# Six stretches between the large stages of an audio tower on one core: fused, split, moved

**Profile.** The page is one execution under the profiler, slowest core; times in us unless marked ns, Lnnn a source line. Parts: engine busy times, 40 slices in busy tenths (PEclk is TensorE's granted clock), DMA queues, the critical chain, the costliest instruction groups (busy, mean ns, idle before and its releaser), DMA issues. The chain is left out here.

```text
span 2278.9 us, 36311 instructions
## 1 busy us (share of the span) xinstructions
PE 1683.8 (74%) x12222; PEld 1362.8 (60%) x12238; DVE 1253.7 (55%) x2614; ACT 1053.5 (46%) x2190; POOL 416.9 (18%) x551
## 2 busy tenths in 40 slices
PE   3699969958824499876499676664984798489995
PEld 2366658646613255565499444443773697479995
DVE  6488853351167799968423659997217211633223
ACT  4578743323335588864122248873422354422221
POOL 0342100007710000001242100000000332034431
PEclk9799969879965699987799887775996799789998
DMA  4200010216530000003465100000004553357775
GB/s 86 75 20 20 22 27 3 66 37 177 168 114 1 6 6 6 3 2 87 150 226 183 66 4 8 7 3 1 13 8 127 156 185 124 115 176 225 221 214 193
DMA packets 137248, 189.86 MB, mean 83 GB/s; under 512 B 51661, under 2 KB 111213, under 8 KB 137069
## 3 DMA queue, kind: packets, MB, share of 16 engines
q1 hardware_dynamic: 116289, 146.91, 21.1%
q0 software_dynamic: 15360, 36.72, 5.6%
q10 hardware_dynamic: 5420, 3.91, 0.7%
HBM read 150.21 MB, written 33.68 MB: 81 GB/s over the span
## 5 line engine op out<-in xcount | busy, mean ns | idle before, releaser
L1014 DVE TENSOR_TENSOR 36_l3f_mlp_hidden<-36_l3f_mlp_gate,36_l3f_mlp_first 128x512 f32<-128x512 f32 x51 | 35.1, 688 | 172.5 <-ACT 36_l3f_mlp_gate L992 105.2
L907 PE MATMUL 36_l3f_mlp_first<-36_l3f_mlp_xT,36_l3f_mlp_w 128*128 128x128 f32 x816 | 100.6, 277 | 0.0
L907 PEld LDWEIGHTS 36_l3f_mlp_first<-36_l3f_mlp_xT,36_l3f_mlp_w 128*128 128x128 f32 x816 | 96.4, 194 | 0.0
L1309 PE MATMUL 2_performer_p_u<-perf_proj,2_performer_yT 128*87 128x512 f32 (+1 forms) x204 | 84.5, 554 | 7.3 <-DVE 2_performer_arg L1470 6.2
L992 ACT ACTIVATE 36_l3f_mlp_gate<-36_l3f_mlp_first 128x512 f32<-128x512 f32 x51 | 30.5, 597 | 115.2 <-PE 36_l3f_mlp_first L912 115.2
L1030 DVE TENSOR_SCALAR 9_l0f_mlp_y<-9_l0f_mlp_second,l0f_routing_weight 128x192 f32<-128x192 f32 x51 | 21.3, 418 | 112.2 <-DMA l0f_results<-9_l0f_mlp_y,l0f_routing_put 81.2
L1028 DVE TENSOR_TENSOR 32_l3a_mlp_y<-32_l3a_mlp_second,l3a_experts_b_rows 128x192 f32<-128x192 f32 x29 | 10.4, 358 | 130.2 <-issue 95.6
L921 PE MATMUL 36_l3f_mlp_second<-l3f_experts_w,36_l3f_mlp_hidden 128*128 x408 | 79.9, 339 | 0.0
L2671 ACT ACTIVATE l1a_p<-14_pla_f,l1a_recip 128x87 int16<-128x87 f32 x272 | 71.7, 353 | 9.2 <-DVE l1a_recip L2746 9.2
L988 ACT ACTIVATE 32_l3a_mlp_hidden<-32_l3a_mlp_first,l3a_experts_b_cols 128x128 f32<-128x128 f32 x174 | 48.1, 375 | 60.1 <-PE 32_l3a_mlp_first L912 59.9
L1014 DVE TENSOR_TENSOR 22_l1f_mlp_hidden<-22_l1f_mlp_gate,22_l1f_mlp_first 128x512 f32<-128x512 f32 x29 | 20.0, 688 | 99.7 <-ACT 22_l1f_mlp_gate L992 99.7
(11 more groups left out here) (933 smaller groups left out, 4948.4 us busy)
## 6 DMA issues: line engine op xcount, KB each, us to landing
36_l3f_mlp_w<-in_L_ffn_w_dram SPq DMA_DIRECT2D x51, 768.0 KB
22_l1f_mlp_w<-in_L_ffn_w_dram SPq DMA_DIRECT2D x29, 768.0 KB, 5.0
32_l3a_mlp_w<-in_L_attn_W_dram SPq DMA_DIRECT2D x29, 576.0 KB, 3.9
9_l0f_mlp_w<-in_L_ffn_down_w_dram SPq DMA_DIRECT2D x51, 192.0 KB
l3a_experts_w<-in_L_attn_W_dram SPq DMA_DIRECT2D x8, 576.0 KB, 8.3
l1a_blocks<-l1a_qkb SPq DMA_DIRECT2D x192, 5.4 KB, 1.8
l1f_experts_w<-in_L_ffn_w_dram SPq DMA_DIRECT2D x8, 384.0 KB, 6.2
l2a_blocks<-l2a_qkb SPq DMA_DIRECT2D x192, 5.4 KB, 1.8
```

The source lines that it names most:

```text
L907: nc.tensor.matmul(to(t + a * PAIRS), of[:, t + a * PAIRS, :], at[:, 0, :], start=(t == 0), stop=True, skip_group_check=True)
L1014: v.tensor_tensor(hidden[j % 2][:], gate[j % 2][:], first[j % 2][1][:, 0, 0:HT, :], ALU.mult).then_inc(hidden_done, 1)
L1309: ins = t.matmul(p_u[:, k, 0:(EIGHT - h) * M], yT[b % 2][:, k, :], proj[:, h:EIGHT, :].rearrange("p h m -> p (h m)"), start=True, stop=True)
```

**Old kernel.**

- median of 3 runs: 2284.58 us (2279.36 to 2289.71)
- profiled execution: 2280.63 us, span 2278.9 us
- PE busy (TensorE matmul): 1683.8 us (74%)
- DVE busy (VectorE): 1253.7 us (55%)
- ACT busy (ScalarE): 1053.5 us (46%)
- POOL busy (GpSimd): 416.9 us (18%)
- mean granted TensorE clock: 0.851

**Computes.**

```python
h = _L0_tok_ref(x, ...)                      # keep 87 of 125 tokens
# layer 0 attention, first part
q_p, k_p = features(qkv, is_query=True), features(qkv, is_query=False)
x = x + einsum(q_p, ctx, d_inv)              # performer
h2 = _layernorm(x, ln2_g, ln2_b)             # then an MLP
# layer 0 feed-forward, end
return _layer_norm(x + moe_out, gamma, beta) # then h + ..., and _layernorm for layer 1
# layer 1 attention
q, k, v = (quant(heads(qlinear(hidden_states, W, b))) for W, b in ...)
probs = pla_softmax(scores)                  # ends in quant(): a maximum over all of it
ctx = quant(einsum(probs, v))
return qlinear(ctx, Wo, bo)
# layer 2 attention
o = einsum(log_int_softmax(attn), v)
o = fq_act(o, s_a2)                          # clip(round(o / s), -128, 127) * s
o = o @ fq_weight(w_proj, sw_proj).T + b_proj
return fq_act(o, s_a3)
```

**Modification.**

- `l2a_close_stage` replaces the two stages at the third attention's end. It works in groups of four batches and pieces of 256 tokens: clip and cast on VectorE, transpose and project on TensorE with the output channels on partitions, scale, bias and round on ScalarE in one pass, clip on VectorE, transpose back, add to `H`, statistics.
- `l0f_tail_stage` computes its norm factors for 12 and 10 tiles apart, and puts other VectorE work between their small operations.
- The performer moves each batch from SBUF to its tiles in SBUF, without HBM, and takes the last tile's statistics alone.
- In the second attention, the clearing of the head blocks moves one stage up, three stages around the maximum of the softmax become one, TensorE multiplies by the identity 32 times at the end of the softmax stage and 14 times in the merged stage (results unread), and the close takes the statistics of a tile one tile later and adds the bias in pairs of tiles.
- In the third attention's front, the clearing waits for six transposes.

```diff
+def l2a_close_stage(kit, H, stats, CX, WP, out_cols, scale):
+    GROUP, EVEN_ROWS = 4, 88
+    SPAN = 2 * TP
+    PIECES = TN // 2
...
+        def _(pe):
+            def turn(g): ...
+            def project(q):
+                if q >= 2:
+                    pe.wait_ge(rounded, q - 1)
+                at = slice(q * SPAN, q * SPAN + wide(q))
+                for h in range(HALVES):
+                    for k in range(HALVES):
+                        ins = nc.tensor.matmul(p_o[q % 2][:, h, 0:wide(q)], WP[:, k, h * KP:(h + 1) * KP], CT[:, k, at],
+                                               start=(k == 0), stop=(k == 1))
+                ins.then_inc(projected, 1)
+            def turn_back(q):
+                pe.wait_ge(limited_ready, q + 1)
+                if q >= 2:
+                    pe.wait_ge(added, 2 * (q - 1))
...
+            turn(0)
+            for g in range(GROUPS):
+                if g + 1 < GROUPS:
+                    turn(g + 1)
+                pe.wait_ge(evacuated, g + 1)
+                for q in pieces_of(g):
+                    project(q)
+                    if q >= 1:
+                        turn_back(q - 1)
+            turn_back(PIECES - 1)
...
+            def scale_up(q):
+                act.wait_ge(projected, q + 1)
+                if q >= 2:
+                    act.wait_ge(limited_ready, q - 1)
+                for h in range(HALVES):
+                    ins = nc.scalar.activation(whole[q % 2][:, h, 0:wide(q)], p_o[q % 2][:, h, 0:wide(q)], ACT.Identity,
+                                               bias=out_cols[:, 1, h:h + 1], scale=out_cols[:, 0, h:h + 1])
...
+            def stage_group(g):
+                if g >= 2:
+                    dve.wait_ge(turned_done, g - 1)
+                v.tensor_scalar(slot[g % 2][:], CX[:, g * GROUP:(g + 1) * GROUP, :], -128.0, 127.0, ALU.max,
+                                ALU.min).then_inc(staged, 1)
+            def limit(q):
+                dve.wait_ge(rounded, q + 1)
+                if q >= 2:
+                    dve.wait_ge(back_done, q - 1)
+                v.tensor_scalar(limited[q % 2][:, :, 0:wide(q)], whole[q % 2][:, :, 0:wide(q)], -128.0, 127.0, ALU.max,
+                                ALU.min).then_inc(limited_ready, 1)
+            def add(q):
+                dve.wait_ge(back_done, q + 1)
+                for i in range(2 * q, 2 * q + 2):
+                    n = rows_of(i)
+                    v.scalar_tensor_tensor(H[0:n, i, :], back[q % 2][0:n, i % 2, 0:D], scale[0:n, :], H[0:n, i, :], ALU.mult,
+                                           ALU.add).then_inc(added, 1)
+                for i in range(2 * q, 2 * q + 2):
+                    dve.wait_ge(added, i + 1)
+                    v.bn_stats(stats[:, i, :], H[:, i, :]).then_inc(stats_done, 1)
...
 # l0f_tail_stage, VectorE
-            find_factors(0)
-            for q, (a, z) in enumerate(PARTS):
-                dve.wait_ge(applied, q + 1)
-                link(v.tensor_tensor(X[:, a:z, :], X[:, a:z, :], across(gb[:, 0, :], 1, z - a), ALU.mult))
...
-            find_factors(1)
+            for q in range(2):
+                for _ in sum_up(q):
+                    pass
+            find_factors(0, 0, sum_up(2))
+            for _ in sum_up(3):
+                pass
+            find_factors(0, 1, join(0))
+            for _ in join(1):
+                pass
+            find_factors(1, 0, join(2))
+            for _ in join(3):
+                pass
+            find_factors(1, 1, iter(()))
 # performer_stage, SyncE
                     sp.wait_ge(added, b + 1)
-                    sp.dma_start(rows[b * NT:(b + 1) * NT], X1[:, b, :]).then_inc(kept, 16)
-                    if b % PREP == PREP - 1:
-                        sp.wait_ge(kept, 16 * (b + 1))
...
-                        sp.dma_start(X2[:, a:z, :], rows[a * TP:z * TP].rearrange("(i p) d -> p i d", p=TP))\
-                            .then_inc(part[q], 16)
+                    for i, p, t, n in pieces(b):
+                        sp.dma_start(X2[p:p + n, i, :], X1[t:t + n, b, :]).then_inc(part[part_of(i)], 16)
 # second attention
+def keep_clock(kit, to, of, count):
+    for _ in range(count):
+        kit.nc.tensor.matmul(to, kit.identb[0:of.shape[0], :], of, start=True, stop=True)
...
+            pe.wait_ge(raw_ready, U)
+            keep_clock(kit, ps[:, 0, 0:512], blocks[0][:, 0, 0:512], 32)
...
-        global_max_stage(kit, "l1a_p_max", [recip[:]], p_max[:])
         with kit.stage("l1a_p_scale") as ctx:
...
+                keep_clock(kit, unread[:, 0:2 * D], VB[:, 0:2, :].rearrange("t b d -> t (b d)"), 14)
...
+                v.tensor_reduce(tops[:], recip[:], AX.XY, ALU.max, apply_absolute_value=True).then_inc(maxed, 1)
...
-                        dve.wait_ge(added, i + 1)
-                        v.bn_stats(stats[:, i, :], H[:, i, :]).then_inc(stats_done, 1)
+                        if i >= 1:
+                            take_stats(i - 1)
```

More of the change, by code:

```diff
@@ L66, in end, with __call__ @@
         self.i, self.k = None, 0
-    def __call__(self, ins):
+    def __call__(self, ins, between=None):
         self.k += 1
         ins.then_inc(self.sem, 1)
+        if between is not None:
+            between()
         at = self.base + self.k
@@ L1154, with performer_stage @@
 EXP2_MAGIC = MAGIC + 127.0
-def performer_stage(kit, X1, Y, H, rows, X2, stats, vectors, later):
+def performer_stage(kit, X1, Y, H, X2, stats, vectors, later):
     nc, dram = kit.nc, kit.dram
@@ L1982, in l0f_tail_stage @@
         loaded = [kit.sem(ctx, f"loaded{q}") for q in range(len(PARTS))]
-        chain, stats_done, var_ready, std_ready, factors_ready, applied, maxed, reduced = (
-            kit.sem(ctx, n) for n in ("chain", "stats_done", "var_ready", "std_ready", "factors_ready", "applied",
-                                      "maxed", "reduced"))
+        chain, cleared, added, weighed, stats_done, var_ready, std_ready, factors_ready, applied, maxed, reduced = (
+            kit.sem(ctx, n) for n in ("chain", "cleared", "added", "weighed", "stats_done", "var_ready", "std_ready",
+                                      "factors_ready", "applied", "maxed", "reduced"))
         block = ctx.enter_context(nc.Block(no_gpsimd_drain=True))
+        halves = ((0, 2), (2, len(PARTS)))
         @block.sync
@@ new lines, in find_factors @@
+            def find_factors(u, h, rest):
+                beside = lambda: next(rest, None)
+                a, z = PARTS[halves[h][0]][0], PARTS[halves[h][1] - 1][1]
+                me, ve, mo, vo = (stats[:, a:z, k] for k in (1, 2, 4, 5))
+                t, m, s, d, x = (of[u][:, a:z] for of in (tmp, mean, var, std, rstd))
+                dve.wait_ge(stats_done, u * TN + z)
+                link(v.tensor_tensor(t, me, mo, ALU.subtract), beside)
+                link(v.scalar_tensor_tensor(m, t, 0.5, mo, ALU.mult, ALU.add))
+                link(v.scalar_tensor_tensor(t, t, D / 4.0, t, ALU.mult, ALU.mult), beside)
+                link(v.tensor_tensor(s, vo, t, ALU.add), beside)
+                link(v.tensor_tensor(s, s, ve, ALU.add), beside)
+                v.tensor_scalar(s, s, 1.0 / D, LN_EPS, ALU.mult, ALU.add).then_inc(var_ready, 1)
+                beside()
+                dve.wait_ge(std_ready, 2 * u + h + 1)
+                link(v.reciprocal(x, d), beside)
+                link(v.tensor_tensor(t, x, x, ALU.mult), beside)
+                link(v.tensor_tensor(t, t, s, ALU.mult), beside)
+                link(v.tensor_scalar(t, t, -1.0, -0.5, ALU.add, ALU.mult), beside)
+                link(v.tensor_tensor(t, t, x, ALU.mult), beside)
+                link(v.tensor_tensor(x, x, t, ALU.add), beside)
+                v.scalar_tensor_tensor(less[u][:, a:z], m, -1.0, x, ALU.mult, ALU.mult).then_inc(factors_ready, 1)
+                for _ in rest:
+                    pass
@@ new lines, in sum_up @@
+            def sum_up(q):
+                a, z = PARTS[q]
+                dve.wait_ge(loaded[q], 16 * R * (2 if z == TN else 1))
+                for r in range(R):
+                    v.tensor_tensor(X[:, a:z, :], X[:, a:z, :], back[r][:, a:z, :], ALU.add).then_inc(added, 1)
+                    yield
+                    dve.wait_ge(added, R * q + r + 1)
+                for i in range(a, z):
+                    v.bn_stats(stats[:, i, :], X[:, i, :]).then_inc(stats_done, 1)
+                    yield
@@ new lines, in join @@
+            def join(q):
+                a, z = PARTS[q]
+                dve.wait_ge(applied, q + 1)
+                v.tensor_tensor(X[:, a:z, :], X[:, a:z, :], across(gb[:, 0, :], 1, z - a), ALU.mult).then_inc(weighed, 1)
+                yield
+                dve.wait_ge(weighed, 2 * q + 1)
+                v.tensor_tensor(H[:, a:z, :], X[:, a:z, :], H[:, a:z, :], ALU.add).then_inc(weighed, 1)
+                yield
+                dve.wait_ge(weighed, 2 * q + 2)
+                for i in range(a, z):
```

(64 more changed lines are left out.)

195 lines of the change are left out of this document (96 added, 99 removed).

**Effect.** New time over old: 0.9909, so faster.

The changed kernel takes 2262.36 us (median of 14 executions, 2250.24 to 2280.95), the kernel before 2286.51 us (14 executions, 2279.36 to 2294.3); the ratio is 0.9909, 95% interval 0.9884 to 0.9934. The 14 executions of the changed kernel fall into two groups: eight from 2250.24 to 2264.19 us and six from 2275.60 to 2280.95 us. The profiled one took 2260.54 us, so it belongs to the first group; no trace of one of the six was taken.

A forecast was written before the change was run, and what follows sets the result against it. The prediction took the serial chain of barrier-closed stages as the bound, with VectorE or a transfer ending the edited stretches. Savings of 5 + 5 + 6 + 7 = 23 us gave 2261 us, 8 times in 10 between 2251 and 2273.

The forecast's parts named there:

- Stages are one chain: Whole kernel: barriers close each stage, so time from a stage's last needed result to the next one's first work counts.
- Performer's end: After the performer's last addition: one direct move and one tile save one transfer and most of the statistics, 5 us.
- Tail of the first expert layer: First expert layer's end: factors in halves shorten VectorE's waits for ScalarE passes; net 5 us saved.
- some 4 us for twice as many small factor operations: First expert layer's tail: cost of doubling the small factor operations when computing in halves, some 4 us.
- Second attention, 6 us: Second attention: fewer boundaries, a clear and a copy gone, warmer clock, moved clears, reordered close statistics; 6 us taken.
- two stage boundaries of 0.9 us: Second attention: two stage boundaries go, about 0.9 us, with a clear and a copy.
- a warmer clock may give one more: Second attention: a warmer clock may save one more us.
- Third attention's end, 7 us: Third attention's close, 36 us before: VectorE has most to do, 21 us plus an estimated 8; saved 7 us.
- estimated 8 us of filling, draining and handshakes: Third attention's new close stage: time added to VectorE's 21 us of work, estimated at 8 us.
- The way in which it could have failed: Third attention's close: each piece's four-engine round trip runs without overlap, 50 us; with identity-product overrun, about 2293 us; slower 0.03.
- the identity products overrun by 10 us: Second attention: part of the strongest contrary case, the identity products overrun by 10 us; total about 2293 us, slower 0.03.

**Why the prediction was right, and what it missed.**

The prediction was 2261 us, 8 times in 10 between 2251 and 2273, from a sum of 23 us saved; measured were 2262.36 us and a gain of 24 us. **The main cause of the gain is five stretches at the ends of stages, where little or nothing overlaps the wait: by the two traces they save 28 us, of which 10.1 us lie in the third attention's end (38.66 to 28.52 us), because VectorE has 21.1 us of work there in place of 32.9. Against it, six of 14 executions took some 19 us more than the others; in three other kernels that differ from this one only in products whose results nobody reads, traces of such long executions show that the second attention's context stage (probabilities times values), which the change does not touch, takes 62.4 us in place of 42.0, because TensorE's granted clock stays at 0.50 (1.2 GHz) for all of it.** That the median is so close to the forecast is luck: the stretches saved more than forecast, the six long executions lost more than was thought of, and the two nearly cancel. The eight executions without the loss have a median of 2257.2 us, the six with it 2276.0 us, outside the range.

- **Stages are one chain, so a shorter end is time saved.** Right. With the third attention's end alone put into the kernel before, its stretch was 10.1 us shorter and the kernel 12 us faster (2274.91 against 2286.91, ratio 0.9952, 0.9931 to 0.9973).
- **Performer's end, 5 us from one transfer and five tiles of statistics less.** Right: 9.15 us from the last addition to the norm became 4.58. With the old route put back into the changed kernel it was 9.0 us again. The loop ahead was 2.6 us longer in the changed kernel's trace, but nothing puts that down to the moves: with direct moves it took between 239.45 us at a mean granted clock of 0.92 and 246.41 us at 0.89.
- **Tail of the first expert layer, 5 us net: less waiting for ScalarE, against some 4 us for twice as many small factor operations.** Right, a little small: 59.35 us became 53.04, and 59.40 again with the old tail put back. VectorE's idle time fell by 8.0 us (12.1 to 4.2), and its busy time grew by 1.7 us (47.2 to 48.9) in place of 4; other work now stands between most of the small operations.
- **Second attention, 6 us.** The number fits (2.5 - 0.8 + 4.6 = 6.3 us), the parts only by half; they were named as two stage boundaries of 0.9 us, 1 us from a warmer clock, 2 from the moved clears and 2 from the close, nearly 7 in all. The clears moved out of the way gave 2.5 us (with the stages ahead of the softmax). The close, which adds the result and takes its statistics, gave 4.6 in place of 2: an addition and its statistics come every 0.58 us in place of 0.71, since the statistics no longer wait for the addition just ahead. But the maximum of the softmax, where three stages became one, lost 0.8 us in the changed kernel's trace. The term that failed there is "a warmer clock may give one more". TensorE multiplies by the identity 14 times in the merged stage, to keep its clock up. These products began after it had stood idle for 2.4 us and the clock had fallen to 0.50; they took 4.64 us and held the stage's end 2.25 us beyond VectorE's last operation. In two other traces they ran at 1.00 (2.4 GHz), took 2.44 us and held nothing, and the context took 41.1 us in place of 42.0. So in these traces they give about 1 us or cost about 2; what decides which is not shown. Without any of them the stretch took 3.5 us, so merging the stages saves 1.3 us by itself.
- **Third attention's end, 7 us.** The mechanism was right: VectorE has most to do, and its work was foreseen (21 us; it was busy 21.06). The term mis-sized is the "estimated 8 us of filling, draining and handshakes": VectorE was idle for 5.0 of the stage's 26.0 us, most of it before the first limited piece. The saving was 10.1 us. The way in which it could have failed did not come: the pieces' round trip through four engines overlaps with that of the next piece, and the stage takes 26 us, not 50; nor did the identity products overrun by 10 us, but by 2.25.
- **What was not seen at all: the context stage has two lengths.** With all products left out, the time from the softmax's last result to the context is 3.5 us in place of 4.8, and nine of 16 executions were long; one trace has a context of 42.2 us, another, of the same kernel, 62.4 us, though TensorE had been idle for 13.6 us before the stage's first product in both. With a pause of 1.3 us added none of five was long, and the median fell from 2275.35 to 2259.46 us. This speaks for the moment at which the stage begins, and against the products and the merged stage as such; but five executions are few, with the 14 products the stage began 5.6 us after the softmax in a trace with a short context and in one with a long context, and no run moved the start to other moments. On this reading, merging three stages, meant to save little more than 1 us there, exposes the kernel to a loss of some 20 us. In the kernel before, the clock rose from 0.50 to 1.00 within the first 4 us of the stage's transposes; in the long executions' traces it never rose. What makes the one moment good and the other bad stays open. So does whether the products change the odds: long were six of 14 executions with both sets, four of ten with the 14, six of seven with the other 32 (at the softmax's end), nine of 16 with none, and these were not all on one chip: without products it was none of four on one and nine of 12 on another.

The Trainium skill, "TensorE: Matmul & The Clock Gate", section "What's actually happening", says that the number of matmuls at the low clock differs from run to run of one kernel, with where the first one falls. The traces agree that one kernel differs from run to run, and go further: of the same kernel without products, one execution ran all 656 products of the context at 0.50, another had a mean of 0.90. The same section's table gives a busy array the full clock; here the measurement decides otherwise, with TensorE busy for 58.16 of 62.36 us at 0.50.

**What to carry to other kernels.**

At the end of a stage count the serial tail, the last transfer, the last engine's passes and the barrier: that is where this tuned kernel of many stages still gave time, and in one stage tried alone all of the saving arrived (10.1 us shorter, the kernel 12 us faster). In a fused stage whose busiest engine has work queued for two pieces, little is lost to handshakes (5.0 us of 26). Where a stage's speed hangs on the clock rising at its start, look at every execution and not only at one trace: two groups of times some 19 us apart were the sign of it here, and it is worth trying a small shift of the start, which can gain more than the time it costs (1.3 us for 15.9 us here). Products added to hold the clock should not stand in a stage whose end has to wait for them.

**What the runs showed that was not expected.**

A stage with TensorE busy 93% of the time (58.16 of 62.36 us) stayed at a granted clock of 0.50 from its first to its last product; in the trace with the same instructions begun 1.3 us later it had a mean of 0.95, and in one without that delay 0.90. The performer's loop, with the same matmuls, took between 239.45 and 246.41 us in five traces, at mean granted clocks between 0.92 and 0.89. With a pause of seven copies of 128x1, 1.28 us, the median was 15.9 us shorter.
